# Turning three more groups of graph 0's attention weights by DMA

**Trace summary.** How to read it: one execution, slowest core, us unless ns; L and a number is a source line. 1 busy time by engine, 2 the same in 40 slices (tenths; PEclk the granted TensorE clock), 3 DMA queues, 4 the chain that set the end, 5 groups by cost and what they waited for, 6 DMA issues and landing times.

```text
span 282.7 us, 7386 instructions; the slowest of 8 cores (279.9 to 282.7 us)
## 1 busy us (share of the span) xinstructions
PE 264.1 (93%) x2611; PEld 168.4 (60%) x2611; DVE 242.0 (86%) x674; ACT 181.0 (64%) x433; POOL 175.3 (62%) x218
## 2 busy tenths in 40 slices
PE   6898999999999999999999999999999979999880
PEld 2454666866786566667576675667656646566440
DVE  1858999999888996998899999989977989879776
ACT  1445999999999888496739799984533520435300
POOL 3599992950766899836933819996862353415672
PEclk9999999999999999999999999999999999999998
DMA  6892002368035430453550619464400150002343
GB/s 146 247 322 104 1 5 84 87 162 308 20 78 187 78 74 0 78 114 63 100 101 9 129 34 170 82 108 79 150 1 2 38 97 17 0 0 53 65 145 111
DMA packets 51716, 25.77 MB, mean 91 GB/s; under 512 B 43104, under 2 KB 49504, under 8 KB 51552
## 3 DMA queue, kind: packets, MB, share of 16 engines
q1 hardware_dynamic: 50528, 23.86, 35.5%
q10 hardware_dynamic: 1152, 1.45, 1.9%
HBM read 13.24 MB, written 1.57 MB: 52 GB/s over the span
## 4 chain that ended last, share of the span: by engine, by line
PE 68%; DVE 13%; DMA 6%; SPq 4%; POOL 3%; issue 3%; ACT 2%; DVEq 0%; ACTq 0%
PE ps L551 27%; PE ps L557 13%; PE ps L652 8%; PE ps L625 7%; PE ps L667 6%; PE ps L612 5%; DMA adj_mix<-in_weights 4%; DVE ln_st L865 1%; SPq L1220 1%; DVE sp L834 1%; DVE xn L890 1%; DMA wt<-nat 1%; PE ps L600 1%; SPq L1200 1%; DVE u_sb L986 1%
## 5 line engine op out<-in xcount | busy, mean ns | idle before, releaser
L551 PE MATMUL ps<-w,ht 128*128 128x384 f16 x432 | 73.8, 326 | 0.4 <-DVE v_nat L952 0.4
L696 ACT ACTIVATE sp<-sp,neg_max 128x512 f32<-128x512 f32 x96 | 68.8, 721 | 1.7 <-DVE neg_max L834 1.6
L834 DVE CUSTOM_DVE_ANT_0 sp<-ps,maskb 128x512 f32<-128x512 f32 x96 | 63.9, 685 | 6.5 <-PE ps L667 4.7
L551 PEld LDWEIGHTS ps<-w,ht 128*128 128x128 f16 x432 | 41.9, 98 | 26.9 <-issue 0.8
L1116 POOL TENSOR_TENSOR w<-hf,w 128x384 f16<-128x384 f32 x32 | 31.4, 989 | 32.5 <-ACT w L787 32.4
L557 PE MATMUL ps<-ident,sp 128*128 128x128 f32 x288 | 36.8, 275 | 0.8 <-ACT sp L696 0.8
L557 PEld LDWEIGHTS ps<-ident,sp 128*128 128x128 f32 x288 | 32.0, 141 | 7.0 <-issue 4.4
L1120 POOL TENSOR_TENSOR nat<-sp,nat 128x512 f16<-128x512 f32 x24 | 28.0, 1181 | 12.1 <-ACT nat L703 12.1
L712 ACT ACTIVATE pt<-ps 128x512 f32<-128x512 f32 x59 | 32.6, 594 | 4.6 <-PE ps L557 4.4
L652 PE MATMUL ps<-w,wt 128*128 128x384 f16 x144 | 26.2, 326 | 0.3 <-POOL wd L529 0.3
L551 PE MATMUL ps<-h_t,w 128*128 128x512 f16 (+1 forms) x135 | 24.9, 336 | 0.0
(11 more groups left out here) (100 smaller groups left out, 492.2 us busy)
## 6 DMA issues: line engine op xcount, KB each, us to landing
u_sb<-in_weights SPq DMA_DIRECT2D x4, 576.0 KB, 8.1
adj_mix<-in_adj SPq DMA_DIRECT2D x2, 1024.0 KB, 7.5
row_t<-in_rows SPq DMA_DIRECT2D x1, 1920.0 KB, 11.8
adj_mix<-in_weights SPq DMA_DIRECT2D x3, 576.0 KB, 6.8
out<-x_res SPq DMA_DIRECT2D x8, 192.0 KB, 2.0
maskb<-in_adj SPq DMA_DIRECT2D x4, 256.0 KB, 8.9
maskb<-in_adj ACTq DMA_DIRECT2D x4, 256.0 KB, 3.4
pt<-in_weights SPq DMA_DIRECT2D x2, 384.0 KB, 11.1
```

What stands on the lines that cost most here:

```text
L551: last = nc.tensor.matmul(dst, left(c, a), right(c, b), start=(n == 0), stop=(n == len(terms) - 1))
L696: nc.scalar.activation(sp[:, r, :], sp[:, r, :], ACT.Exp, bias=neg_max[:, n:n + 1], scale=-1.0, accum_out=z_att[:, n:n + 1]).then_inc(expe ...
L834: nc.vector.tensor_tensor_reduce(sp[:, r, :], ps[:, SCORE_BANKS[n % G], :], maskb[:, t, :], -SCORE_SCALE, BIG, ALU.add, ALU.min, neg_max[: ...
```

**Starting point.**

| what | us |
|---|---|
| time, median of 3 runs (lowest to highest) | 286.97 (284.17 to 287.03) |
| the profiled execution's own time | 284.39 |
| its span on the slowest core (others 279.9 to 282.7) | 282.7 |
| TensorE busy | 264.1 |
| VectorE busy | 242.0 |
| ScalarE busy | 181.0 |
| GpSimd busy | 175.3 |

**Task.**

```python
h = maximum(layernorm(x), 0)                          # x: 16 x 512 x 384, adj: 16 x 512 x 512
q, k, v = heads(h @ Wq + bq), heads(h @ Wk + bk), heads(h @ Wv + bv)      # 12 heads of 32
scores = einsum('bhqd,bhkd->bhqk', q, k) / sqrt(32) + beta * adj
scores = where(adj > 0, scores, -9e15)
x = x + einsum('bhqk,bhkd->bhqd', softmax(scores), v)
h = maximum(layernorm(x), 0)
for wl, bl, ws, bs, wr, br, g, beta in two_layers:    # mixing
    a = softmax(h @ h.T / sqrt(384)) * adj
    attn = a / (a.sum(-1) + 1e-10)
    ctx = (attn * upper) @ (h @ wl.T + bl) + diag(attn) * (h @ ws.T + bs) + (attn * lower) @ (h @ wr.T + br)
    h = relu(layernorm(ctx) * g + beta)
out = x + h
```

**Modification.** Steps 7, 9 and 11 of graph 0 (units 28 to 31, 36 to 39 and 44 to 47) are crossed too. `split_graph(0)` thereby becomes true, so ScalarE and GpSimd write V of graph 0 in f16 halves as well ("vs"). The loads at the head of the kernel (first and remaining columns of the weights of Q and K, all of V's, the masks, V's bias) get slots of their own in the queue of SyncE: "hw", "hr", "hv", "hm", "hb". All slots, lags and bank holds are set anew, which gives every engine another order and many pieces another bank. No instruction changes its shape.

```diff
--- before.py
+++ after.py
@@ -71,7 +71,7 @@
        "pr": LAYERS * MATS * T, "wt": LAYERS * T, "cx": LAYERS * T}
 
 CROSSED = {"h1": set(), "xt": set(), "wt": set(), "steps": set()}
-CROSSED["steps"] = {(1, k) for k in range(0, STEPS, 2)}
+CROSSED["steps"] = {(0, 7), (0, 9), (0, 11)} | {(1, k) for k in range(0, STEPS, 2)}
 CROSSED["wt"] = {(b, k) for b in range(B) for k in range(LAYERS * T)}
 
 
...
+put("hb", 0, -496.54)
+put("hm", 0, -589.38, -532.2, -517.47, -446.47)
+put("hr", 0, -553.29, -534.37)
+put("hv", 0, -597.03)
+put("hw", 0, -597.07, -592.11)
-put("h1", 0, -356.73, -184.73, -175.59, -130.44)
-put("qk", 0, -91.16, -53.78, -1.62, -0.57, 1.37, 16.92)
-put("v", 0, -46.27, 4.65, 5.32, 8.75)
-put("vs", 0, -130.6, -47.86, 34.77, 475.67)
-put("h1", 1, 21.16, 21.16, 21.16, 21.16)
-put("qk", 1, 24.06, 29.48, 32.17, 40.04, 52.5, 57.21)
-put("v", 1, 49.03, 50.01, 53.08, 53.87)
-put("vs", 1, 49.06, 49.06, 49.06, 49.06)
+put("h1", 0, -86.5, -78.21, -45.45, -45.18)
+put("qk", 0, -39.68, -37.78, -1.05, 1.08, 4.24, 7.74)
+put("v", 0, -15.75, -15.13, -12.33, -5.67)
+put("vs", 0, -16.53, -1.24, 2.71, 7.39)
+put("h1", 1, 17.06, 17.06, 17.06, 17.69)
+put("qk", 1, 24.07, 31.62, 32.75, 37.29, 40.62, 46.44)
+put("v", 1, 48.42, 48.42, 48.42, 50.4)
+put("vs", 1, 53.04, 53.04, 53.04, 53.04)
...
-HELD = {"cx": 2.01, "h1": 0.95, "ot": 1.43, "pr": 2.31, "pv": 1.13, "qk": 2.78, "tu": 1.05, "u": 0.46, "v": 1.85, "wt": 0.6, "xt": 1.15}
+HELD = {"cx": 0.62, "h1": 0, "ot": 1.06, "pr": 1.52, "pv": 1.29, "qk": 3.62, "tu": 1.5, "u": 1.19, "v": 3.52, "wt": 1.05, "xt": 1.24}
 
 
 def lag(engine, kind, b):
@@ -1212,17 +1217,20 @@
 
             for t in range(0, T, 2):
                 sp_q.dma_start(x_res[:, 0, t, :], by_tile(x, 0)[:, t, :]).then_inc(x_loaded[t], 16)
-            for j in (WQ, WK):
-                sp_q.dma_start(staged(j)[:, :, FIRST], weight_source(j)[:, :, FIRST]).then_inc(w_loaded[stage_of(j)], 16)
-            sp_q.dma_start(staged(WV), weight_source(WV)).then_inc(wv_loaded, 16)
-            load_mask(0, 0)
-            for j in (WQ, WK):
-                sp_q.dma_start(staged(j)[:, :, REST], weight_source(j)[:, :, REST]).then_inc(rest_loaded[j], 16)
-            sp_q.dma_start(row_t[:, BV, :], rows[:, BV, :]).then_inc(bv_loaded, 16)
-            for t in range(1, T):
-                load_mask(0, t)
+
             def step(kind, b, k):
-                if kind == "x1":
+                if kind == "hw":
+                    sp_q.dma_start(staged(k)[:, :, FIRST], weight_source(k)[:, :, FIRST]).then_inc(
+                        w_loaded[stage_of(k)], 16)
+                elif kind == "hr":
+                    sp_q.dma_start(staged(k)[:, :, REST], weight_source(k)[:, :, REST]).then_inc(rest_loaded[k], 16)
+                elif kind == "hv":
+                    sp_q.dma_start(staged(WV), weight_source(WV)).then_inc(wv_loaded, 16)
+                elif kind == "hb":
+                    sp_q.dma_start(row_t[:, BV, :], rows[:, BV, :]).then_inc(bv_loaded, 16)
+                elif kind == "hm":
+                    load_mask(0, k)
+                elif kind == "x1":
                     sp_q.dma_start(x_res[:, 1, :, :], by_tile(x, 1)).then_inc(x1_loaded, 16)
                 elif kind == "rw":
                     sp_q.dma_start(row_t[:, BV + 1:, :], rows[:, BV + 1:, :]).then_inc(rows_loaded, 16)
```

More of the change, by code:

```diff
@@ L105, in put @@
         SLOTS[kind, b, first + k] = round(100 * slot)
[L108 to L112, removed]
-put("h1", 0, -356.73, -184.73, -175.59, -130.44)
[L114 to L122, removed]
-put("qk", 0, -91.16, -53.78, -1.62, -0.57, 1.37, 16.92)
-put("rw", 0, -59.93)
@@ L132 @@
[L132 to L142, removed]
@@ L143 @@
-put("en", 1, -209.13, -184.41, 8.09, 176.85, 276.13, 364.96, 435.16, 559.56)
-put("ex", 1, 115.73, 115.73, 116.37, 130.04, 166.93, 167.09, 179.11, 229.41)
-put("fo", 1, 455.65, 561.98, 701.84, 864.31)
-put("h1", 1, 21.16, 21.16, 21.16, 21.16)
[L147 to L156, removed]
-put("qk", 1, 24.06, 29.48, 32.17, 40.04, 52.5, 57.21)
@@ L165 @@
-put("wd", 1, 138.87, 141.89, 147.97, 147.97, 219.98, 263.62, 282.11, 333.63)
-put("wt", 1, 120.69, 123.46, 125.84, 135.21, 174.97, 184.94, 187.79, 254.61)
-put("xt", 1, 105.69, 111.98, 114.5, 114.5, 144.66, 154.81, 156.82, 157.23)
-LAGS = {
[11 rows of a table removed]
+put("ad", 0, 58.08)
+put("co", 0, -66.91)
+put("cx", 0, 67.87, 68.92, 69.7, 71.89, 89.84, 93.83, 96.12, 107.06)
+put("ex", 0, 58.37, 60.12, 60.12, 64.37, 77.95, 78, 78, 81.6)
+put("fo", 0, 105.17, 110.67, 116.58, 120.7)
+put("h1", 0, -86.5, -78.21, -45.45, -45.18)
@@ new lines @@
+put("hb", 0, -496.54)
[3 more added lines that the diff above has]
+put("hw", 0, -597.07, -592.11)
+put("la", 0, -509, -221.7, -217.88, -193.31, 48.33, 48.33, 48.33, 53.05, 69.37, 69.84, 72.8, 72.8, 91.75,
+    100.98, 105.92, 108.42)
+put("lb", 0, -205.12, -163.52, -145.62, -76.65, 48.4, 51.06, 51.06, 54.33, 69.67, 71.1, 73.7, 74, 94.43,
+    103.08, 111.73, 111.73)
+put("mk", 0, -97.8, -30.14, 0.97, 3.54)
+put("ot", 0, 14.36, 14.69, 23.77, 25.82, 28.81, 38.57, 38.58, 43.13, 45.19, 47.83, 47.83, 51.75)
@@ new lines @@
+put("pr", 0, 52.93, 53.4, 55.94, 56.38, 57.23, 59.98, 59.98, 59.98, 61.76, 61.76, 63.08, 64.81, 75.02, 75.79,
+    80.39, 80.63, 80.63, 80.73, 82.91, 83.06, 83.06, 84.78, 84.92, 85.76)
+put("pv", 0, 11.47, 11.47, 14.51, 20.23, 26.76, 26.76, 34.53, 41.56, 41.56, 47.07, 47.07, 50.06)
+put("qk", 0, -39.68, -37.78, -1.05, 1.08, 4.24, 7.74)
+put("rw", 0, 14.37)
+put("tu", 0, 0.68, 3.05, 3.05, 3.87, 5.25, 7.04, 7.04, 9.34, 11.13, 11.13, 11.87, 11.87, 15.45, 15.45, 15.47,
+    15.47, 18.45, 20.05, 20.91, 20.91, 21.82, 23.21, 23.21, 25.07, 25.88, 28.42, 28.71, 29.16, 29.16, 29.29,
+    29.45, 30.95, 34.05, 36.25, 36.25, 36.25, 36.25, 36.25, 39.99, 40.01, 43.39, 43.75, 43.75, 43.75, 43.75,
+    44.4, 46.95, 47.22)
@@ new lines @@
+put("u", 0, 58.65, 58.65, 58.65, 58.65, 76.6, 76.6, 76.6, 78.69)
+put("v", 0, -15.75, -15.13, -12.33, -5.67)
+put("vs", 0, -16.53, -1.24, 2.71, 7.39)
+put("wd", 0, 62.06, 66.52, 66.52, 69.43, 85.76, 85.76, 87.18, 87.18)
+put("wl", 0, -217.05, -98.71, -95.46, -69.89, -54.6, 45.22, first=3)
+put("wm", 0, -86.62, -39.21)
+put("wm", 0, 13.11, 22.05, 22.65, 32.49, 34.01, 55.49, first=3)
+put("wr", 0, -26.51, -25.07)
+put("wt", 0, 61.5, 61.84, 61.84, 66.99, 81.34, 81.34, 85.16, 85.16)
+put("wv", 0, -130.95)
@@ new lines @@
+put("x1", 0, -455.24)
+put("xt", 0, 51.62, 52.01, 55.16, 57.21, 72, 74.08, 74.08, 75.18)
+put("ad", 1, 116.95)
+put("cx", 1, 142.01, 143.28, 146.66, 152.69, 197.58, 202.73, 217.98, 259.76)
+put("en", 1, 6.89, 79, 152.06, 152.06, 177.51, 177.51, 226.92, 292.07)
+put("ex", 1, 123.89, 123.89, 129.48, 137.22, 168.36, 170.38, 176.59, 191.54)
+put("fo", 1, 274.21, 294.76, 318.68, 366.31)
+put("h1", 1, 17.06, 17.06, 17.06, 17.69)
+put("la", 1, 2.01, 2.01, 2.01, 12.01, 91.73, 101.68, 116.77, 116.77, 144.56, 147.18, 150.26, 154.85, 199.49,
+    209.99, 220.3, 279.24)
@@ new lines @@
+put("lb", 1, 14.13, 14.13, 14.13, 14.13, 101.07, 108.56, 119.11, 120.27, 146.14, 151.08, 155.62, 156.12,
+    200.35, 235.85, 314.69, 372.43)
+put("mk", 1, 42.03, 48.92, 49.27, 54.7)
+put("mm", 1, 44.09, 44.09, 52.71, 52.71)
+put("ot", 1, 65.46, 67.27, 67.27, 73.78, 75.77, 81.41, 83.57, 87.62, 89.04, 94.16, 113.48, 113.48)
+put("pr", 1, 115.67, 118.85, 118.85, 119.12, 119.12, 122.43, 125.84, 127.41, 127.88, 129.43, 129.89, 140.53,
+    155.35, 158.12, 158.12, 162.08, 171.07, 172.27, 172.27, 175.56, 178.28, 178.28, 178.28, 194.69)
@@ new lines @@
+put("pv", 1, 61.37, 61.37, 65.46, 69.84, 72.8, 72.85, 81.8, 81.8, 87.32, 90.69, 109.51, 109.68)
+put("qk", 1, 24.07, 31.62, 32.75, 37.29, 40.62, 46.44)
+put("tu", 1, 48.58, 48.58, 51.41, 52.5, 52.5, 54.22, 57.7, 57.7, 58.24, 60.37, 60.37, 60.39, 60.81, 62.25,
+    64.8, 66.8, 66.8, 67.03, 68.37, 68.37, 72.14, 72.14, 72.14, 72.25, 75.08, 75.08, 77.06, 78, 78.14, 78.14,
+    78.7, 80.39, 80.39, 80.42, 82.57, 82.57, 86.82, 86.82, 87.94, 87.94, 87.94, 89.95, 89.95, 92.2, 103,
+    105.83, 105.92, 106.26)
@@ L182 @@
+put("u", 1, 123.77, 124.34, 124.34, 125.27, 166.25, 166.72, 166.72, 166.76)
+put("v", 1, 48.42, 48.42, 48.42, 50.4)
+put("vs", 1, 53.04, 53.04, 53.04, 53.04)
+put("wd", 1, 130.57, 138.16, 139.89, 144.2, 173.96, 187.1, 192.72, 206.75)
+put("wt", 1, 125.53, 128.67, 130.75, 138.72, 171.15, 173.3, 177.51, 195.13)
+put("xt", 1, 109.29, 116.15, 122.09, 122.09, 152.09, 157.58, 159.93, 161.5)
+LAGS = {
[11 rows of a table added]
 }
-HELD = {"cx": 2.01, "h1": 0.95, "ot": 1.43, "pr": 2.31, "pv": 1.13, "qk": 2.78, "tu": 1.05, "u": 0.46, "v": 1.85, "wt": 0.6, "xt": 1.15}
+HELD = {"cx": 0.62, "h1": 0, "ot": 1.06, "pr": 1.52, "pv": 1.29, "qk": 3.62, "tu": 1.5, "u": 1.19, "v": 3.52, "wt": 1.05, "xt": 1.24}
```

**After the run.** New time over old: 1.043, so slower.

The kernel after takes 299.35 us (median of 4 runs, 296.10 to 299.42) against 286.3 us before, which is the median of four runs too, the three of the table ahead and one more: 1.043 times the time, 95% interval 1.039 to 1.048. The profiled execution has a span of 297.7 us, 15.0 us more than before, and its cores lie between 286.5 and 297.7 us, where before they lay within 2.8 us.

A forecast was written before the change was run, and what follows sets the result against it. TensorE was taken to bound graph 0's and graph 1's attention, with ScalarE and VectorE close behind. Of 6.3 us taken off TensorE about two thirds was credited, 286.97 - 4.2 = 282.8 us, range 278.5 to 287.5.

The forecast's parts named there:

- TensorE was said to bound the stage: Graph 0's attention, roughly 20 to 112 us, and graph 1's after it: TensorE busy 50.6 of 52, 39.5 of 40, 73 of 73.
- 2.1 us off TensorE, 6.3 us for three: Graph 0's three newly crossed steps: 1.90 us transposes plus 0.99 product minus 0.78 f16 product saved on TensorE per step.
- The sum: Attention stage: 6.3 us off TensorE against added ScalarE and GpSimd work, about two thirds credited: 286.97 - 4.2 = 282.8 us.
- 4.3 and 17.8 us more: Graph 0's attention: ScalarE's f16 halves less nine evictions, net 4.3 us; GpSimd's halves 17.8 us, into 92 us with 66 busy.
- The head loads only change order: Loads at the kernel's head: said to change only in order, with no time put on them.
- The strongest way to the other side: Graph 0's attention: ScalarE and GpSimd bound, exponentials late, 4.3 us on path, nothing won, 291 us; slower by over 1%: 0.09.

**Why the prediction was wrong.**

The main cause of the slowdown: the new order issues the 1,920 KB load of the mixing rows at 63.3 us, 2 us ahead of the first attention weights of graph 0 that go by DMA. Both travel in SyncE's queue. The first two transposes behind the load landed 11.2 and 10.7 us after their issue instead of 3.2 us, the second held the queue for 7.95 us, so the fourth went out 8.0 us after its data was ready, and TensorE stood for 6.2 us and came back at the lower clock. Moving that one load to about 17 us took the kernel from 299.4 to 290.4 us, 8.9 of the 13.1 us lost, and the median from issue to landing in this place from 10.7 to 4.1 us. By the ratios to the kernel before that is 2.7 of 4.3 points. None of the five other edits, three of them on top of this one, came below that time. TensorE's second wait, 4.9 us at 103 to 108 us, shrank to between 1.2 and 2.7 us on the eight cores with it, which no run explains.

The loads beside the last transposes of a step may have a part too, which no run separates. The Trainium skill, "DMA: Bandwidth & Descriptors", section "Issuing engines are not separate DMA queues", says that transfers run on the same 16 DMA engines and interleave, whichever engine issued them. The trace agrees: two transposes issued by SyncE right behind two 256 KB mask loads of ScalarE's queue landed in 9.6 and 8.9 us, and in 7.2 and 6.6 us with the rows load early, instead of 3.2.

Point by point:

- TensorE was said to bound the stage, with ScalarE and VectorE close behind. This was right for the kernel before, 39.7 of 40 us busy from 60 to 100 us on core 0. It isn't so after the change: TensorE was busy 30.5 of 40 us.
- Each step by DMA was to take 2.1 us off TensorE, 6.3 us for three. The mechanism was right and the size too large. With the rows load early, TensorE's busy time over the whole kernel is 0.8 to 4.1 us less than before on the eight cores, 260.2 against 264.0 us on core 1. The sum had taken 1.90 us for a step's 16 transposes and 0.99 for its product from the chain, and 0.78 for the f16 product. By the groups of instructions of core 1, 48 fewer transposes saved 3.6 us where the sum had 5.7, the f32 products 3.1, and the f16 products cost 2.6. So the transposes are the term that was too large: the 240 that are left take 0.138 us each where the 288 took 0.127, and why they do is not shown. In the kernel after, core 0 lost even this: 265.4 us busy against 264.1, with the clock at its lower level behind each stand.
- ScalarE and GpSimd were to get 4.3 and 17.8 us more. ScalarE got 3.9 us and GpSimd 17.9 us. These terms were right (twelve evictions went, ScalarE's from 59 to 50 and VectorE's from 13 to 10), and so was the place where GpSimd fills: with the rows load early it works 38.0 of 40 us from 60 to 100 us on core 1, and 24.9 before.
- "The head loads only change order" was all that it said of the loads. This is the step that failed. The sum looked at the loads at the head and passed over the load of the mixing rows, whose slot moves too (`put("rw", 0, -59.93)` becomes `put("rw", 0, 14.37)`), and over all DMA: the term for the DMA path was put at nothing, and it was worth 8.9 us. It had no term for how long a transpose takes to be issued and to land, nor for what else is in the queue when it does. The new transposes are the first work of this kernel on which TensorE waits for a DMA in graph 0's attention, and they start at 65.4 us where the old ones started at 94.2 us.
- The strongest way to the other side was put as ScalarE and GpSimd becoming the bound, at 291 us. The number is close to what is left once the load is out of the way, 290.4 us, with TensorE idle 6.8 of 40 us at full clock. That is luck as far as is known, since no run showed 4.3 us of ScalarE landing on the path. As the first cause it was the wrong one.
- The clock was not in the sum. On core 0 it was granted at 1.00 from the start to 80 us and at 0.83 in both stretches from 80 to 120 us, and it fell only after TensorE had stood. The Trainium skill, "TensorE: Matmul & The Clock Gate", section "Part 1: The HAM clock gate", has two levels, 1.2 and 2.4 GHz. The trace agrees: the grant was 0.50 at 82 to 86 us and the f16 product took 1.47 us instead of 0.78.

What stays open is the remaining 1.6% (95% interval 0.6 to 2.6). All of it arises ahead of graph 0's mixing, which on core 0 starts at 115.2 us with the rows load early and at 108.3 us before; from there to the end that run takes 171.6 us and the kernel before 174.4. Three things are seen there, and no run separated them. GpSimd is busy 38.0 of 40 us from 60 to 100 us and carries the chain of waits from 73 to 92 us. The last two transposes of step 11 take 7.2 and 6.6 us to land beside two mask loads, and TensorE waits 1.2 to 2.7 us for them; no run moved the mask loads. And TensorE already loses about 1.5 us from 40 to 60 us, ahead of the first half of a weight, where ScalarE is busy all 20 us. Moving 3.5 us of GpSimd's work from 73 us to 97 us removed the waits for transposes but not the time (293.0 us), as TensorE then waited 6.0 us for masked scores and lost 0.5 to 2.2 us from 100 to 130 us. Moving the last weight's load did nothing (291.7 us), and handing GpSimd's low halves to VectorE, which had no room for them, took 300.2 us. Nor is it shown how good the new orders are without the crossing: with TensorE's transposes put back into them the kernel took 302.4 us, but they were not made for that work. The crossing put into the old orders took 312.4 us, as TensorE came to two of the three products before their halves were written.

**What to carry to other kernels.**

When work moves from an engine to the DMA queues, cost it as a latency: from the last half written, through the place in the queue, to the landing, against the time at which the consumer comes. Then list the bulk loads that are issued within that time, on any queue, and put them where no one waits on DMA. In this kernel the DMA engines were almost idle from 30 to 60 us (busy 0.01 to 0.13 of the time), and a single slot for one load decided 9 us. In a diff of hundreds of slots, read first those of the largest transfers.

**What was not expected of the hardware.**

- An issue can block. A transpose of the kernel before takes 1.26 us of SyncE's queue (median of 24); behind 2.5 MB of loads one took 7.95 us, and what stood behind it was issued late as well.
- One schedule gives different times on the eight cores when a wait hangs on contended DMA: 2.0 to 11.7 us of waiting and spans from 286.5 to 297.7 us in one execution. With the load moved away the spans of the profiled execution were within 2.2 us, those of two further ones within 3.4 and 4.0. The kernel before has up to 6.2 us in some executions, so only a wide spread, here 8.5 to 11.2 us, is a reason to look for such a wait.
- Twelve transposes of 128 x 1024 f16 added 12,672 packets (51,716 to 64,388), 1,056 each, for 3.15 MB. The share of the DMA engines' time taken by SyncE's queue rose from 35.5 to 44.6%.
